# Gates of a mixture stage: from a selector product on TensorE to rows in memory, read back by DMA broadcast

## What was changed

After the routing, TensorE transposes all gates once in fp32 (four 128x128 blocks), VectorE saves them as fp32 and as fp16 high and low halves, and SyncE stores the three to device memory. From there SyncE reads, for each half group of 4 experts, their gate rows for the group's 512 tokens by a DMA that broadcasts them to 128 partitions: 1 MB into one of four buffers, 2 MB a group, 32 MB in all. The small matrix `cT`, which TensorE needs for the second bias, is read by three DMAs a group. The first four broadcasts also wait for the low halves of the weights, since a buffer lies on the raw weights. The gelu output goes to PSUM bank 2 or 3, and the gate product reads it there and the gates from SBUF. The selector product, the transposes of each group's gates, the padded copies and their copy back are gone.

```diff
-        ident16 = sb("ident16", [128, 128], fp16)
         ones = sb("ones", [128, 128])
-        selector = sb("selector", [128, E, 128], fp16)
-        pair = sb("pair", [128, E])
         rank = sb("rank", [128, E])
...
-        cpad = sb("cpad", [128, 2, T, 128], fp16)
         cT = sb("cT", [128, 2, GW], fp16)
+        gateT = XN[:, 0, :]
+        gateT_parts = XN[:, 1, :].bitcast(fp16).rearrange("p (i n) -> p i n", i=2)
+        gate_rows = nc.dram_tensor("gate_rows", [B, E, N], fp32).ap()
+        gate_parts = nc.dram_tensor("gate_parts", [2, B, E, N], fp16).ap()
...
-        wT_scaled = hT[:, 0, 0:D]
+        wT_scaled = sb("wT_scaled", [128, D])
         U = hT
+
+        HALF = E // 2
+        spread_in = [t.rearrange("p (t e n) -> p t e n", t=T, e=HALF)
+                     for t in (adj_in[:, :, :].rearrange("p a c -> p (a c)"), raw[:, 0:T * GW],
+                               hT[:, :, :].rearrange("p a c -> p (a c)"), sb("spread", [128, T * GW])[:, :])]
...
+            sp.wait_ge(gates_saved, 3)
+            sp.dma_start(gate_rows.rearrange("(q b) e n -> (b e) q n", q=4),
+                         gateT.rearrange("p (q n) -> p q n", q=4)).then_inc(gates_stored, 16)
+            for i in range(2):
+                sp.dma_start(gate_parts[i].rearrange("(q b) e n -> (b e) q n", q=4),
+                             gateT_parts[:, i, :].rearrange("p (q n) -> p q n", q=4)).then_inc(gates_stored, 16)
+            sp.wait_ge(gates_stored, 16 * 3)
+
+            def spread_gates(g, i):
+                part = gate_rows[bass.ds(g * T, T), i % 2 * HALF:(i % 2 + 1) * HALF, :]
+                sp.dma_start(spread_in[i], part.partition_broadcast(128)).then_inc(spread_loaded[i], 16)
+
+            def load_c(g, p):
+                for row, i in ((32, 1), (0, 0), (64, 0)):
+                    sp.dma_start(cT[row:row + E, p, :].rearrange("e (t n) -> e t n", t=T),
+                                 gate_parts[i, bass.ds(g * T, T), :, :].rearrange("t e n -> e t n")).then_inc(c_loaded[p], 16)
+
+            sp.wait_ge(big_loaded, BIG_LOADS)
+            sp.wait_ge(split_low, 3)
+            for i in range(4):
+                spread_gates(i // 2, i)
+            load_c(0, 0)
+            load_c(1, 1)
+            with sp.Fori(1, G // 2) as it:
+                for i in range(4):
+                    g = it * 2 + i // 2
+                    hc_ready.wait(sp, it * (2 * E) + (i * HALF - (2 * E - HALF)))
+                    spread_gates(g, i)
+                    if i % 2 == 0:
+                        moe_made.wait(sp, g - 1)
+                        load_c(g, i // 2)
...
-                act.activation(h32[:, k % 2, :], bank(k % 2), ACT.Gelu, bias=cols[:, B + E + k % E:B + E + k % E + 1],
+                act.activation(bank(2 + k % 2), bank(k % 2), ACT.Gelu, bias=cols[:, B + E + k % E:B + E + k % E + 1],
...
-            def gates(g, p):
-                c_turned.wait(dve, g - 1)
-                src = O[:, bass.ds(g * T * E, T * E)].rearrange("p (t e) -> p t e", e=E)
-                own_g(dve.tensor_scalar(cpad[:, p, :, 0:E], src, 1.0, None, ALU.mult))
-                own_g(dve.tensor_scalar(cpad[:, p, :, 64:64 + E], src, 1.0, None, ALU.mult))
-                dve.tensor_tensor(cpad[:, p, :, 32:32 + E], src, cpad[:, p, :, 0:E],
-                                  ALU.subtract).then_inc(cpad_ready.sem, 1)
-
-            def gates_copy(g, p):
-                c_turned.wait(dve, g + 1)
-                if not (isinstance(g, int) and g < 2):
-                    down_made.wait(dve, g * E - E)
-                dve.tensor_copy(cT[:, p, :], bank(6).bitcast(fp16)[:, 0:GW]).then_inc(c_saved.sem, 1)
-
-            def gate_hidden(n, k):
+            dve.sem_inc(gates_made, 1)
+            dve.wait_ge(gates_turned, 1)
+            dve.tensor_copy(gateT_parts[:, 0, :], bank(6)).then_inc(gates_saved, 1)
+            dve.tensor_copy(gateT, bank(6)).then_inc(gates_saved, 1)
+            dve.wait_ge(gates_saved, 1)
+            dve.tensor_tensor(gateT_parts[:, 1, :], bank(6), gateT_parts[:, 0, :], ALU.subtract).then_inc(gates_saved, 1)
+            dve.wait_ge(gates_saved, 3)
+
+            def gate_hidden(n, k, i, use):
                 gelu_done.wait(dve, n + 1)
-                cb_made.wait(dve, n + 1)
                 hl_ready.wait(dve, n - 1)
-                dve.tensor_tensor(hc32[:, k % 2, :], bank(2 + k % 2), h32[:, k % 2, :],
-                                  ALU.mult).then_inc(hc_ready.sem, 1)
+                if k % HALF == 0:
+                    dve.wait_ge(spread_loaded[i * 2 + k // HALF], use * 16)
+
+                def tokens(t):
+                    return t.rearrange("p (t n) -> p t n", t=T)
+                dve.tensor_tensor(tokens(hc32[:, k % 2, :]), tokens(bank(2 + k % 2)),
+                                  spread_in[i * 2 + k // HALF][:, :, k % HALF, :], ALU.mult).then_inc(hc_ready.sem, 1)
...
-            def turn_gates(g, p):
-                cpad_ready.wait(pe, g + 1)
-                if not (isinstance(g, int) and g < 1):
-                    c_saved.wait(pe, g)
-                for j in range(T):
-                    ins = pe.transpose(bank(6).bitcast(fp16)[:, j * N:(j + 1) * N], cpad[:, p, j, :], ident16[:, :])
-                ins.then_inc(c_turned.sem, 1)
...
-            def spread(g, k, p):
-                n = g * E + k
-                hc_ready.wait(pe, n - 1)
-                if k == 0:
-                    c_saved.wait(pe, g + 1)
-                pe.matmul(bank(2 + k % 2), selector[:, k, :], cT[:, p, :], start=True, stop=True).then_inc(cb_made.sem, 1)
-
-            def down(g, k, p):
+            def down(g, k, p, use):
                 n = g * E + k
                 hl_ready.wait(pe, n + 1)
                 if k == 0:
                     x2_saved.wait(pe, g - 1)
+                    pe.wait_ge(c_loaded[p], use * (16 * 3))
...
+            pe.wait_ge(gates_made, 1)
+            for q in range(4):
+                ins = pe.transpose(bank(6)[:, q * 128:(q + 1) * 128], lg[1][:, q * 128:(q + 1) * 128], ident[:, :])
+            ins.then_inc(gates_turned, 1)
             for k in range(E):
-                first_step(0, k, 0)
+                up(0, k)
                 if k == LAG:
                     pe.wait_ge(split_low, 3)
                 if k >= LAG:
-                    down(0, k - LAG, 0)
+                    down(0, k - LAG, 0, 1)
```

More of the change, by code:

```diff
@@ L213, in graph_network @@
         exp_out = sem("exp_out")
-        cpad_ready = count("cpad_ready")
-        c_turned = count("c_turned", 2)
-        c_saved = count("c_saved")
+        gates_made = sem("gates_made")
+        gates_turned = sem("gates_turned")
+        gates_saved = sem("gates_saved")
+        gates_stored = sem("gates_stored")
+        c_loaded = [sem(f"c_loaded{p}") for p in range(2)]
+        spread_loaded = [sem(f"spread_loaded{i}") for i in range(4)]
         up_made = count("up_made")
         gelu_done = count("gelu_done", 2)
-        cb_made = count("cb_made")
         hc_ready = count("hc_ready", 2)
@@ L223, in graph_network @@
         down_made = count("down_made", 4)
-        moe_made = count("moe_made")
+        moe_made = count("moe_made", 1)
         x2_saved = count("x2_saved", 2)
@@ L271, in graph_network @@
         CHUNKS = B // CB
+        G0_LOADS, B1_LOADS, SMALL, LATE, BIG_LOADS = 16 * 2, 16 * 2, 16 * (9 + 3), 16 * 5, 16 * 4
         block = ctx.enter_context(nc.Block())
@@ L320, in _ @@
                 stored[p].wait(sp, 16 * (G // 2))
-        G0_LOADS, B1_LOADS, SMALL, LATE, BIG_LOADS = 16 * 2, 16 * 2, 16 * (9 + 3), 16 * 5, 16 * 4
         @block.gpsimd
@@ L338, in _ @@
             own(g_.memset(mb1[:, :], 0.0))
-            own(g_.memset(cpad[:, :, :, :], 0.0))
+            own(g_.memset(cT[:, :, :], 0.0))
             for e in range(E):
                 own(g_.memset(rank[:, e:e + 1], float(E - e)))
-            own(g_.tensor_tensor(pair[:, :], ident[:, 0:E], ident[:, 32:32 + E], ALU.add))
             g_.sem_inc(ident_made, 1)
@@ L502, in _ @@
             act.wait_ge(weights_loaded, SMALL)
-            own(act.activation(ident16[:, :], ident[:, :], ACT.Copy))
             act.wait_ge(prep_pe, 1)
             own(act.activation(cols[:, 0:B + 2 * E], bank(6)[:, 0:B + 2 * E], ACT.Copy))
-            own(act.activation(wT_scaled, bank(6)[:, 128:256], ACT.Copy, scale=WS))
+            own(act.activation(wT_scaled[:, :], bank(6)[:, 128:256], ACT.Copy, scale=WS))
             own(act.activation(wTh[:, :], bank(6)[:, 128:256], ACT.Copy, scale=WS))
@@ L546, in _ @@
             own(act.activation(g1b_rows[:, :, :], g1b[:, :].unsqueeze(1).broadcast_to([128, T, D]), ACT.Copy, scale=WS))
-            own(act.activation(selector[:, :, :], pair[:, :].unsqueeze(2).broadcast_to([128, E, 128]), ACT.Copy))
             highs((m1h[:, :], m1raw))
@@ L909, in extras @@
                     ffn_stats(g - 1, range(k * 2 - 10, k * 2 - 8))
[L911 to L915, removed]
             for k in range(E):
-                if k == 4:
```

(28 more changed lines are left out.)

## The computation

```python
logits = tokens @ router_w.T
probs = softmax(logits)
rw, re = top_k(probs, 2)
rw = rw / maximum(rw.sum(-1), 1e-12)
combine = zeros((N, E)).at[arange(N)[:, None], re].set(rw)
out = tokens
for e in range(8):
    h = gelu(tokens @ w1[e] + b1[e])
    y = h @ w2[e] + b2[e]
    out = out + combine[:, e:e + 1] * y
```

## Baseline

| what | value |
|---|---|
| time, median of 3 | 635.01 us |
| profiled execution, span | 633.6 us |
| busy: TensorE, its weight load | 509.1 us (80%), 411.5 us (65%) |
| busy: VectorE, ScalarE, GpSimd | 439.4, 420.4, 294.9 us |
| chain that ended last | PE 65%, DVE 14%, issue 10%, ACT 5%, DMA 3% |
| HBM read, written | 12.01 MB, 4.19 MB |
| the gates are complete | at 122.5 us of the span |
| first gate product | at 125.96 us |
| a 256 KB store of the output, issue to landing | 2.3 us |
| first mixture stage | about 123 to 329 us |

### One profiled run, no edit

How to read it: one execution, slowest core, us unless ns; L and a number is a source line. 1 busy time by engine, 2 the same in 40 slices (tenths; PEclk the granted TensorE clock), 3 DMA queues, 4 the chain that set the end, 5 groups by cost and what they waited for, 6 DMA issues and landing times.

```text
span 633.6 us, 16960 instructions
## 1 busy us (share of the span) xinstructions
PE 509.1 (80%) x4753; PEld 411.5 (65%) x4754; DVE 439.4 (69%) x1116; ACT 420.4 (66%) x798; POOL 294.9 (47%) x270
## 2 busy tenths in 40 slices
PE   0299585279999999999996999835449999999990
PEld 0299474046766776667664877623239999899990
DVE  3568778886777777777775599978844446556465
ACT  4299677256777777777778888538624467675764
POOL 4554367356777777777763466645601101111100
PEclk9999855599999999999998899955559999999996
DMA  8535400000000000000000000000000001101012
GB/s 241 145 101 144 131 2 1 0 2 2 1 0 0 0 0 0 0 0 0 0 1 2 2 0 0 1 1 0 0 0 3 1 0 34 33 17 50 0 52 83
DMA packets 26064, 16.54 MB, mean 26 GB/s; under 512 B 1602, under 2 KB 23986, under 8 KB 26034
## 3 DMA queue, kind: packets, MB, share of 16 engines
q1 hardware_dynamic: 25104, 15.88, 8.8%
q10 hardware_dynamic: 932, 0.33, 0.3%
HBM read 12.01 MB, written 4.19 MB: 26 GB/s over the span
## 4 chain that ended last, share of the span: by engine, by line
PE 65%; DVE 14%; issue 10%; ACT 5%; DMA 3%; DVEq 1%; POOL 1%; SPq 0%; ACTq 0%; POOLq 0%
PE PS L1202 30%; PE PS L1331 12%; PE PS L1498 4%; PE PS L1319 4%; PE PS L1229 3%; DMA X<-in_x 3%; DVE stats L747 2%; PE PS L1269 2%; PE PS L1237 2%; DVE frac L981 1%; ACT XN L453 1%; PE PS L1452 1%; PE PS L1209 1%; DVE XN L763 1%; ACT adjT L676 1%
## 5 line engine op out<-in xcount | busy, mean ns | idle before, releaser
L384 POOL TENSOR_TENSOR hl<-ZT,hh 128x512 f16<-128x512 f32 x128 | 148.8, 1164 | 75.2 <-ACT hh L563 74.1
L557 ACT ACTIVATE adj_in<-PS,cols 128x512 f32<-128x512 f32 x128 | 88.1, 689 | 59.2 <-PE PS L1202 59.0
L882 DVE TENSOR_TENSOR ZT<-PS,adj_in 128x512 f32<-128x512 f32 x128 | 88.2, 689 | 51.6 <-POOL hl L384 42.1
L1331 PE MATMUL PS<-w2h,hh 128*128 128x128 f16 x512 | 94.2, 222 | 1.3 <-POOL hl L384 1.3
L1331 PE MATMUL PS<-w2l,hh 128*128 128x128 f16 x512 | 94.1, 221 | 0.0
L1331 PE MATMUL PS<-w2h,hl 128*128 128x128 f16 x512 | 94.1, 221 | 0.0
L453 ACT ACTIVATE XN<-X,nmr,rstd 128x128 f32 (+1 forms) x188 | 78.6, 484 | 8.0 <-DVE adjT L1034 4.8
L563 ACT ACTIVATE hh<-ZT 128x512 f16<-128x512 f32 x128 | 79.5, 621 | 4.6 <-DVE ZT L882 4.0
L665 ACT ACTIVATE adj_in<-PS 128x512 f32<-128x512 f32 x64 | 38.2, 597 | 61.6 <-PE PS L1202 61.6
L1202 PE MATMUL PS<-raw,hT 128*128 x512 | 67.9, 276 | 1.1 <-issue 1.1
L419 POOL COPY hh<-XTh 128x512 f16 x16 | 9.9, 622 | 124.1 <-PE PS L1202 124.1
(11 more groups left out here) (250 smaller groups left out, 1291.1 us busy)
## 6 DMA issues: line engine op xcount, KB each, us to landing
adj_in<-in_adj SPq DMA_DIRECT2D x16, 256.0 KB, 2.9
out_dram<-X SPq DMA_DIRECT2D x16, 256.0 KB, 2.3
raw<-in_L_ffn_w SPq DMA_DIRECT2D x2, 512.0 KB, 5.1
raw<-in_L_ffn_W SPq DMA_DIRECT2D x1, 1024.0 KB, 8.6
X<-in_x SPq DMA_DIRECT2D x1, 768.0 KB, 6.6
X<-in_x SPq DMA_DIRECT2D x1, 256.0 KB, 2.7
g0w<-in_L_gnn_weight ACTq DMA_DIRECT2D x1, 64.0 KB, 4.7
g0b<-in_L_gnn_bias ACTq DMA_DIRECT2D x1, 64.0 KB, 6.1
```

Of the source, the lines that this page charges most:

```text
L384: g_.tensor_tensor(hl[:, k % 4, :], hc32[:, k % 2, :], hh[:, k % 4, :], ALU.subtract).then_inc(hl_ready.sem, 1)
L557: act.activation(h32[:, k % 2, :], bank(k % 2), ACT.Gelu, bias=cols[:, B + E + k % E:B + E + k % E + 1], scale=1.0 / WS).then_inc(gelu_don ...
L882: dve.tensor_tensor(hc32[:, k % 2, :], bank(2 + k % 2), h32[:, k % 2, :], ALU.mult).then_inc(hc_ready.sem, 1)
L1331: ins = pe.matmul(o, a[:, k % 4, s], c[:, w], start=(k == 0 and j == 0 and i == 0), stop=False, skip_group_check=True)
```

## Forecast, written ahead of the run

TensorE sets the pace before, at 1.54 us a step; after the change a two-buffer loop at 1.34 us, plus part of a mask product, takes over. Sum: 635.0 - 15 (steady) + 8 (start), about 628 us, range 615 to 641.

## On the chip

About level: a run takes 0.46% less time than it did.

The changed kernel took 632.73 us (median of 5 runs, 632.25 to 633.15) against 635.92 us before, a ratio of 0.9954 with a 95% interval of 0.9941 to 0.9967. It is faster by half a per cent, 3.2 us where 7 were forecast. The profiled span went from 633.6 to 630.8 us.

A forecast was written before the change was run, and what follows sets the result against it.

The forecast's parts named there:

- The steady stage: First mixture stage after its start: a group of eight steps goes from 12.3 us to 11.2 to 11.6, over 15 groups minus 11 to 16 us.
- a loop through two buffers: Gate product to ScalarE rounding to GpSimd low half and back: takes over from TensorE as limit at 1.34 us a step.
- a mask product that adds to it: VectorE's 1.62 us mask product once a group, in the two-buffer loop without slack: 0.5 to 0.9 us of it charged.
- The start: From gates ready to first gate product: transposes, copies, store and first 1 MB broadcast add 8 us, serial for everything behind.
- The way to the other side: Mixture stage: broadcasts miss the expected rate, the loop waits at 1 MB per 6.5 us, group 13 us, about 652 us; slower 0.26.

## Looking back

### Why the prediction missed the size

**Measured outcome and its main cause.** The kernel went from 635.92 to 632.73 us (ratio 0.9954, interval 0.9941 to 0.9967), because two large amounts nearly cancel. Without the selector product a steady group of eight steps takes 11.31 us instead of 12.71, and from the third group to the end 18.4 us are won. At the start of the stage 15.7 us are lost, since the gates now go out to memory and come back before the first gate product, and since TensorE waits for a small load (`cT`, for the second bias) queued behind the first four large ones. With that one wait moved to where the data is read the kernel took 626.52 us, and with the first broadcasts also freed from the gates (reading other data of the same size) 615.09 us: 6.2 us less, and 11.4 us less again.

**The steady stage: right, and somewhat more than forecast.** The prediction said that TensorE set the pace and that a group would fall to 11.2 to 11.6 us; it fell to 11.31. With one idle product of the selector's size put back a group took 12.49 us and the kernel 648.29, so this is TensorE's time. The forecast gain of 11 to 16 us was too small because the group before was taken as 12.3 us, from 26 steps counted in 40 us. Read from gate products 12 groups apart it was 12.71, which is 25.2 steps in 40 us: the count took in steps that the ends of the stretch cut.

**What would limit next: not shown as predicted.** The prediction took a loop through two buffers, 1.34 us a step, as the next limit, with a mask product that adds to it. Four buffers in place of two gave 11.42 us a group, so more buffers there free nothing. With the mask product cut to one column in 128 it was 11.11, so its columns cost 0.2 us where 0.5 to 0.9 were charged for it. That the measured 11.31 lies within the forecast 11.2 to 11.6 is therefore no proof of this reasoning, and in part luck. TensorE's own work is 12.71 - 8 x 0.216 - 0.22 = 10.76 us, an estimate from the 0.216 us between the starts of its products. Of the 0.55 us above that, 0.43 stand in the trace as late starts of TensorE's second-weight products, whose weight load in most cases waited for the low half; the kernel before has none. What makes the low half late is open; the chain across all engines, by which TensorE's second-weight products follow three steps behind, is a candidate, and a longer lag wasn't tried.

**The start: the step that failed.** The prediction charged 8 us, "serial for everything behind it", for transposes, copies, store and first broadcast. The first gate product came 10.96 us later than before (0.64 of it were there before the gates were ready), so this term was 10.3 us. The copies ended at 126.4 us, the stores had landed at 130.0 and the first 1 MB at 136.9: the store, put at 2.3 us or a little more, took 3.6, and the broadcast, put at 5.6, took 6.9. With the wait for store and broadcast gone the kernel took 11.4 us less.

What was missing in the sum altogether is the second wait. The diff puts TensorE's wait for `cT` ahead of a group's first second-weight product, while only the bias product behind the eighth reads it, and issues the loads behind 4 MB of broadcasts. TensorE stood in front of that product until 145.15 us; with the wait moved it ran at 139.93, so some 5.2 of its 16.9 idle us are this load's. The first-weight product of the fifth step comes behind it in TensorE's order, so after four steps everything stood, and VectorE idled 6.15 us. Moving the wait gave 6.2 us back. The Trainium skill, page "DMA: Bandwidth & Descriptors", section "Queues, rings and completion order", says that each DMA engine takes a queue's descriptors in ring order; the trace agrees, with 8 KB loads that were issued from 132.45 us on and held TensorE to 145.15, while the last of the four broadcasts ahead of them landed at 145.2.

The sum had no term either for TensorE's clock, which comes back later after the longer pause: the granted clock was 0.67 from 123 to 143 us and 0.70 from 143 to 160, against 0.84 and 0.92 before, and behind 145.15 us second-weight products start 0.107 us apart, which is the lower of the clock's two levels (1.2 GHz), where 0.055 us is the pace at the upper (2.4 GHz). This is part of the 15.7 us, and no run prices it by itself.

So the sum should have read -18 for the steady part and +16 for the start: its two terms were -15 and +8. The start was charged at half of what it cost. That the time came out within 5 us of the forecast 628 is luck in part, as the steady part was too small in the sum and made up for some of it.

**The way to the other side: did not happen.** The prediction feared that broadcasts at 1 MB per four steps couldn't be kept up. With them cut to one partition the kernel took 632.01 us and a group 11.32 us, so they cost nothing in the steady stage. In the stretch from 160 to 320 us they moved 179 GB/s on average at a DMA share of 55%.

### What to carry to other kernels

When data takes a new way through memory, cost its first trip separately from its steady flow: the steady flow was free here, and the first trip took 11.4 us that nothing hid. List for the first round what is issued in which order on the queue and where each landing is waited for; a few KB behind 4 MB cost 6.2 us, and moving the wait to the instruction that reads them gave that back. And take the period of a loop from two instances of the same instruction many rounds apart, since a count of steps in a short stretch takes in those that its ends cut: 26 in 40 us, where 25.2 was the pace.

### What the runs showed of the hardware

- The broadcasts ran faster than the transfers of the kernel before had let expect. Where four of them were in flight, the 40 slices from 122 to 150 us show up to 415 GB/s, against the 290 GB/s that the prediction worked out from a stretch with 78 GB/s at a share of 0.27:

```profile
GB/s 0 0 0 0 0 0 0 95 278 218 158 0 18 301 304 173 193 211 240 339 398 398 413 415 386 401 383 383 383 385 310 276 290 334 336 234 91 0 0 0
```

- The gelu of 128x512 took 662 ns into PSUM and 689 ns into SBUF, and the gate product 689 ns whether the gates or the gelu output came from SBUF.
- A VectorE operation on four columns (the mask product cut to one column in 128), both inputs in SBUF, took 923 ns on average beside GpSimd's low halves. Its size can't be the reason, as the first mask product of all 512 columns, with no low half beside it, took 690 ns; beside low halves the whole one took 1462 ns on average. The Trainium skill, page "SBUF — State Buffer", section "SBUF: two separate sides", describes a port pair that such a VectorE operation and a GpSimd operation can only hold in turn. The trace agrees: the small product started at 231.53 us and ended at 232.42, and the low half beside it, begun at 231.25, takes 1.16 us and so ended at 232.41. Two low halves took 2.72 us around the whole mask product, and 2.38 us around the small one.
